# The tail of a decoder layer in eight stages of two token tiles instead of four stages of four

## The diff under test

The tail has eight stages of two tiles. VectorE sums the first tile of a stage and TensorE the second, so eight tiles go to each engine. Loads are of 2 MB, each with a semaphore of its own; stores are of 256 KB. TensorE's sums go round four PSUM banks instead of two. The statistics of a stage are followed on VectorE by the scaling of the stage before, so that the last stage alone has its scaling right behind its own statistics.

```diff
--- before.py
+++ after.py
...
         s_x = [S[f"m_in{b}"] for b in range(XRING)]
         s_to = [S[f"m_to{r}"] for r in range(2 * YRING)]
         s_ss = [S["m_ss0"], S["m_ss1"]]
-        s_y8 = [S[f"m_y8{q}"] for q in range(4)]
+        s_y8 = [S[f"m_y8{q}"] for q in range(STAGES)]
 
         def scattered(engine, n):
             engine.wait_ge(s_to[n % (2 * YRING)], 16 * (n // (2 * YRING) + 1))
@@ -1367,14 +1367,14 @@
                         sp.dma_start(x2, x2_dram.rearrange("(t p) d -> p t d", p=P)).then_inc(S["m_x2"], 16)
                 for n in range(BLOCKS - 2 * YRING, BLOCKS):
                     scattered(sp, n)
-                for q in range(4):
-                    sp.dma_start(y8[:, 4 * q:4 * q + 4, :, :].rearrange("p t k d -> p (t k d)"),
-                                 y_dram.rearrange("(p n) d -> p (n d)", p=P)[:, q * TT * K_TOP * D:(q + 1) * TT * K_TOP * D]).then_inc(s_y8[q], 16)
+                for q in range(STAGES):
+                    sp.dma_start(y8[:, 2 * q:2 * q + 2, :, :].rearrange("p t k d -> p (t k d)"),
+                                 y_dram.rearrange("(p n) d -> p (n d)", p=P)[:, q * 2 * K_TOP * D:(q + 1) * 2 * K_TOP * D]).then_inc(s_y8[q], 16)
                 out_v = out.rearrange("(t p) d -> p t d", p=P)
-                for q in range(4):
-                    sp.wait_ge(S["m_final"], 4 * q + 4)
-                    sp.dma_start(out_v[:, 4 * q:4 * q + 4, :], acc[:, 4 * q:4 * q + 4, :]).then_inc(S["m_store"], 16)
-                sp.wait_ge(S["m_store"], 64)
+                for q in range(STAGES):
+                    sp.wait_ge(S["m_final"], 2 * q + 2)
+                    sp.dma_start(out_v[:, 2 * q:2 * q + 2, :], acc[:, 2 * q:2 * q + 2, :]).then_inc(S["m_store"], 16)
+                sp.wait_ge(S["m_store"], 16 * STAGES)
 
             @block.tensor
             def _(pe):
@@ -1495,17 +1495,17 @@
                     if i >= 3:
                         down(i - 3, at)
 
-                for q in range(4):
-                    t = 4 * q + 3
+                for q in range(STAGES):
+                    t = 2 * q + 1
                     pe.wait_ge(s_y8[q], 16)
-                    pe.wait_ge(S["m_base"], q + 1)
+                    pe.wait_ge(S["m_base"], q // 2 + 1)
                     if q == 0:
                         pe.wait_ge(S["m_xT"], PAIRS)
-                    if q >= 2:
-                        pe.wait_ge(S["m_final"], 4 * (q - 1))
-                    nc.tensor.matmul(ps[:, q % 2, 0:D], ident[:], acc[:, t, :], start=True, stop=False)
+                    if q >= 4:
+                        pe.wait_ge(S["m_final"], 2 * (q - 3))
+                    nc.tensor.matmul(ps[:, q % 4, 0:D], ident[:], acc[:, t, :], start=True, stop=False)
                     for k in range(K_TOP):
-                        last = nc.tensor.matmul(ps[:, q % 2, 0:D], ident[:], y8[:, t, k, :], start=False, stop=(k == K_TOP - 1))
+                        last = nc.tensor.matmul(ps[:, q % 4, 0:D], ident[:], y8[:, t, k, :], start=False, stop=(k == K_TOP - 1))
                     last.then_inc(S["m_total"], 1)
 
             @block.scalar
@@ -1591,9 +1591,9 @@
                                                  in_=yb[:, p % YRING, u, :], in_offset=None,
                                                  bounds_check=P * NT * K_TOP - 1, oob_is_err=False).then_inc(s_to[n % (2 * YRING)], 16)
 
-                for q in range(4):
+                for q in range(STAGES):
                     pool.wait_ge(S["m_var"], q + 1)
-                    nc.gpsimd.tensor_tensor(rstd[:, 4 * q:4 * q + 4], ve[:, 4 * q:4 * q + 4], power[:], ALU.pow).then_inc(S["m_rstd"], 1)
+                    nc.gpsimd.tensor_tensor(rstd[:, 2 * q:2 * q + 2], ve[:, 2 * q:2 * q + 2], power[:, 0:2], ALU.pow).then_inc(S["m_rstd"], 1)
 
             @block.vector
             def _(dve):
@@ -1671,31 +1671,28 @@
                     tiles = slice(4 * q, 4 * q + 4)
                     nc.vector.tensor_tensor(acc[:, tiles, :], acc[:, tiles, :], x2[:, tiles, :], ALU.add).then_inc(S["m_base"], 1)
                 dve.wait_ge(S["m_base"], 4)
-                for q in range(4):
-                    tiles, three = slice(4 * q, 4 * q + 4), slice(4 * q, 4 * q + 3)
-                    whole_of = [acc[:, t, :] for t in range(4 * q, 4 * q + 3)] + [ps[:, q % 2, 0:D]]
-                    dve.wait_ge(s_y8[q], 16)
-                    link(nc.vector.tensor_tensor(y8[:, three, 0:4, :], y8[:, three, 0:4, :], y8[:, three, 4:8, :], ALU.add))
-                    link(nc.vector.tensor_tensor(y8[:, three, 0:2, :], y8[:, three, 0:2, :], y8[:, three, 2:4, :], ALU.add))
-                    link(nc.vector.tensor_tensor(y8[:, three, 0, :], y8[:, three, 0, :], y8[:, three, 1, :], ALU.add))
-                    link(nc.vector.tensor_tensor(acc[:, three, :], acc[:, three, :], y8[:, three, 0, :], ALU.add))
-                    dve.wait_ge(S["m_total"], q + 1)
-                    for n_t, t in enumerate(range(4 * q, 4 * q + 4)):
-                        link.n += 1
-                        nc.vector.bn_stats(stats[:, t, :], whole_of[n_t]).then_inc(S["r_dve"], 1)
-                    dve.wait_ge(S["r_dve"], link.n)
-                    for t in range(4 * q, 4 * q + 4):
-                        link.n += 1
-                        nc.vector.bn_aggr(mv[:, t, :], stats[:, t, :]).then_inc(S["r_dve"], 1)
-                    dve.wait_ge(S["r_dve"], link.n)
-                    nc.vector.tensor_scalar(ve[:, tiles], mv[:, tiles, 1], EPS, None, ALU.add).then_inc(S["m_var"], 1)
-                    dve.wait_ge(S["m_rstd"], q + 1)
-                    for n_t, t in enumerate(range(4 * q, 4 * q + 4)):
-                        nc.vector.tensor_scalar(acc[:, t, :], whole_of[n_t], mv[:, t, 0:1], rstd[:, t:t + 1],
-                                                ALU.subtract, ALU.mult).then_inc(S["m_final"], 1)
+                for q in range(STAGES + 1):
+                    if q < STAGES:
+                        t = 2 * q
+                        dve.wait_ge(s_y8[q], 16)
+                        link(nc.vector.tensor_tensor(y8[:, t, 0:4, :], y8[:, t, 0:4, :], y8[:, t, 4:8, :], ALU.add))
+                        link(nc.vector.tensor_tensor(y8[:, t, 0:2, :], y8[:, t, 0:2, :], y8[:, t, 2:4, :], ALU.add))
+                        link(nc.vector.tensor_tensor(y8[:, t, 0, :], y8[:, t, 0, :], y8[:, t, 1, :], ALU.add))
+                        link(nc.vector.tensor_tensor(acc[:, t, :], acc[:, t, :], y8[:, t, 0, :], ALU.add))
+                        dve.wait_ge(S["m_total"], q + 1)
+                        link.last_of(nc.vector.bn_stats(stats[:, t + u, :], (acc[:, t, :], ps[:, q % 4, 0:D])[u]) for u in range(2))
+                        link.last_of(nc.vector.bn_aggr(mv[:, t + u, :], stats[:, t + u, :]) for u in range(2))
+                        nc.vector.tensor_scalar(ve[:, t:t + 2], mv[:, t:t + 2, 1], EPS, None, ALU.add).then_inc(S["m_var"], 1)
+                    if q:
+                        t = 2 * (q - 1)
+                        dve.wait_ge(S["m_rstd"], q)
+                        for u in range(2):
+                            nc.vector.tensor_scalar(acc[:, t + u, :], (acc[:, t, :], ps[:, (q - 1) % 4, 0:D])[u], mv[:, t + u, 0:1],
+                                                    rstd[:, t + u:t + u + 1], ALU.subtract, ALU.mult).then_inc(S["m_final"], 1)
 
 
 SHARED = I_SHARED // I_MOE
+STAGES = NT // 2
 BLOCKS = 192
 assert BLOCKS >= NT * K_TOP + E - 1 and BLOCKS % 2 == 0
 PAIRS = BLOCKS // 2
```

More of the change, by code:

```diff
@@ L1306, in mixture @@
                                 "m_in0 m_in1 m_in2 m_in3 m_in4 m_in5 m_T m_xT m_U m_R m_Th m_Q m_D m_pick m_goal m_Y "
-                                "m_to0 m_to1 m_to2 m_to3 m_to4 m_to5 m_acc m_base m_total m_y80 m_y81 m_y82 m_y83 m_var m_rstd m_final m_store")
+                                "m_to0 m_to1 m_to2 m_to3 m_to4 m_to5 m_acc m_base m_total m_y80 m_y81 m_y82 m_y83 m_y84 m_y85 m_y86 m_y87 m_var m_rstd m_final m_store")
         s_x = [S[f"m_in{b}"] for b in range(XRING)]
```

## What the kernel has to compute

```python
def _layernorm(x, axis=-1, eps=1e-05):
    m = jnp.mean(x, axis=axis, keepdims=True)
    v = jnp.var(x, axis=axis, keepdims=True)
    return (x - m) / jnp.sqrt(v + eps)
...
        routed, _ = jax.lax.scan(body, jnp.zeros_like(xf), (up_w, down_w, combine.T))
        shared = relu2(xf @ shared_up_w) @ shared_down_w
        return (routed + shared).reshape(B, S, Hd)
...
    x = _layernorm(x + _L0_ffn_ref(x, ...), axis=-1)
```

## The kernel as it stood

| what | value |
|---|---|
| median of 3 runs | 1508.13 us (1506.97 to 1513.87) |
| the profiled execution, its own time | 1507.8 us |
| its span | 1506.0 us |
| mean granted clock of TensorE | 0.918 |
| busy over the span: TensorE, VectorE, ScalarE, GpSimd | 82%, 61%, 52%, 33% |
| loads of the tail, `w_flat<-y_dram` | 4 of 4096.0 KB, 26.0 us from issue to landing (median) |
| the tail, from the issue of its first load to the end of the span | 1443.06 to 1506.0 us |

### One profiled run, no edit

How to read it: one execution, slowest core, us unless ns; L and a number is a source line. 1 busy time by engine, 2 the same in 40 slices (tenths; PEclk the granted TensorE clock), 3 DMA queues, 4 the chain that set the end, 5 groups by cost and what they waited for, 6 DMA issues and landing times. The chain is left out here.

```text
span 1506.0 us, 22573 instructions
## 1 busy us (share of the span) xinstructions
PE 1228.6 (82%) x6688; PEld 630.3 (42%) x6688; DVE 919.5 (61%) x3619; ACT 785.7 (52%) x1497; POOL 500.3 (33%) x429
## 2 busy tenths in 40 slices
PE   3548799999999999999999985887970699999933
PEld 2331343344333334333332341222550588888822
DVE  2309588766878677778768879942500355455447
ACT  1351456765666665666666663675320366656600
POOL 1523104120223300223300000477760277777720
PEclk9875799999999999999999997999895799999967
DMA  7597105332325402324411120244999977777475
GB/s 267 170 294 221 42 1 141 91 88 87 88 70 133 144 15 73 87 80 123 130 43 33 44 58 1 82 155 154 364 374 355 315 235 236 235 235 238 131 294 223
DMA packets 141673, 231.54 MB, mean 154 GB/s; under 512 B 22874, under 2 KB 121317, under 8 KB 139504
## 3 DMA queue, kind: packets, MB, share of 16 engines
q1 hardware_dynamic: 119520, 172.66, 37.5%
q0 software_dynamic: 17408, 42.00, 7.5%
q10 hardware_dynamic: 4624, 15.41, 3.1%
HBM read 143.00 MB, written 95.37 MB: 158 GB/s over the span
## 5 line engine op out<-in xcount | busy, mean ns | idle before, releaser
L1123 ACT ACTIVATE probs<-ps 128x512 f32<-128x512 f32 (+1 forms) x832 | 472.0, 600 | 278.8 <-PE ps L906 276.9
L859 PE MATMUL ps<-k_flat,q_aug 96*128 96x401 bf16 (+1 forms) x1024 | 332.6, 352 | 54.9 <-DVE mx L868 31.7
L868 DVE CUSTOM_DVE_ANT_0 ps<-ps,spare 128x401 f32<-128x401 f32 (+1 forms) x512 | 280.1, 605 | 130.7 <-PE ps L859 129.2
L906 PE MATMUL ps<-q_aug,k_flat 99*128 99x512 bf16 (+1 forms) x832 | 315.6, 389 | 38.6 <-ACT probs L1123 14.2
L868 DVE CUSTOM_DVE_ANT_0 ps<-ps,bias 128x401 f32<-128x401 f32 (+1 forms) x512 | 280.1, 605 | 86.4 <-PE ps L859 85.2
L859 PEld LDWEIGHTS ps<-k_flat,q_aug 96*128 96x128 bf16 x1024 | 100.7, 99 | 337.1 <-DVE mx L868 233.3
L1590 POOL DMA_INDIRECT y_dram<-qk,goals x192 | 190.8, 994 | 120.5 <-ACT qk L1565 77.8
L919 PE MATMUL ps<-probs,v_aug 128*17 128x512 f32 (+1 forms) x1664 | 223.1, 609 | 0.9 <-ACT probs L1123 0.5
L906 PEld LDWEIGHTS ps<-q_aug,k_flat 99*128 99x128 bf16 (+1 forms) x832 | 81.9, 100 | 175.6 <-ACT probs L1123 108.3
L868 DVE DVE_READ_ACCUMULATOR2_ANT mx<- 128x1 f32 x1024 | 145.1, 142 | 0.0
L1656 DVE SCALAR_TENSOR_TENSOR spare<-columns,of_block,arena 128x64 f32<-128x64 f32 x384 | 86.4, 280 | 80.0 <-DMA arena<-xs_dram 80.0
(11 more groups left out here) (257 smaller groups left out, 1406.0 us busy)
## 6 DMA issues: line engine op xcount, KB each, us to landing
arena<-xs_dram SPq DMA_DIRECT2D x192, 192.0 KB
k_flat<-k_dram SPq DMA_DIRECT2D x16, 1200.8 KB, 8.5
w_flat<-y_dram SPq DMA_DIRECT2D x4, 4096.0 KB, 26.0
arena<-in_mask SPq DMA_DIRECT2D x16, 800.5 KB, 5.0
xs_dram<-no_row SPq DMA_DIRECT2D x64, 192.0 KB, 2.5
k_dram<-parts SPq DMA_DIRECT2D x24, 384.0 KB, 4.2
w_flat<-in_up_w SPq DMA_DIRECT2D x32, 256.0 KB, 8.8
w_flat<-in_down_w SPq DMA_DIRECT2D x16, 512.0 KB, 8.8
```

What stands on the lines that cost most here:

```text
L859: nc.tensor.matmul(ps[:, n % MAX_BANKS, 0:w], q_aug[0:ROWS, group % SLOTS, j, t * P:(t + 1) * P], k_aug[0:ROWS, group % SLOTS, j, c0:c0 + ...
L868: nc.vector.tensor_tensor_reduce(out=ps[:, n % MAX_BANKS, 0:w], in0=ps[:, n % MAX_BANKS, 0:w], in1=bias[z % 2][:, t, c0:c0 + w], scale=1.0 ...
L906: last = nc.tensor.matmul(ps[0:w, bk, :], k_aug[:, group % SLOTS, j, k * P:k * P + w], q_aug[:, group % SLOTS, j, :], start=not masked, st ...
L1123: nc.scalar.activation(probs[0:KW[k], n % PRING, :], ps[0:KW[k], score_bank(n), :], ACT.Exp, scale=HD ** -0.5).then_inc(S["s_exp"], 1)
```

## Measured

Change in run time: -0.61%.

| | kernel before | with the change |
|---|---|---|
| median | 1508.55 us (1503.79 to 1517.65, 16 runs) | 1499.16 us (1495.39 to 1507.91, 16 runs) |
| ratio to before | | 0.9939, 95% interval 0.992 to 0.9958 |
| span of the profiled execution | 1506.0 us | 1497.9 us |
| tail: from the issue of its first load to the end of the span | 62.94 us | 54.23 us |
| the last scaling ends, after that issue | 59.24 us | 51.58 us |

The kernel is 0.6% faster. The tail is worked out from the traces (1506.0 - 1443.06 and 1497.9 - 1443.67); between the two profiled executions it took 8.7 us less, more than the 8.1 us between their spans, since the work ahead of it ended 0.6 us later with the change.

A forecast was written before the change was run, and what follows sets the result against it. VectorE was taken to bound the tail: first statistics end at 1458.1, seven stages of 5.0 us reach 1493, last power and scaling 1494.2 to 1495, span 1498.3 instead of 1506.0. Predicted 1500.8 us, range 1497.5 to 1504.5.

The forecast's parts named there:

- VectorE bounds the tail before: Tail before the change: VectorE, at 11.83 us a stage, ends last, and the span closes 3.7 us after it.
- Eight stages of about 5.0 us on VectorE: VectorE's tail: 2.9 us of sums, 1.2 of statistics, 0.9 of scaling a stage; eight stages 40 us against 47.
- The first load near 1450.3, a slow first sum on TensorE, VectorE's first statistics about 1457: Tail's start: half a load takes about 4.85 us, TensorE's first sum 6.6 us, and VectorE's first statistics wait for it.
- TensorE keeps its clock through gaps of half a microsecond: TensorE's eight tail sums: short gaps should keep its clock up, as it stood at 1.00 after 3.1 us of idleness.
- the strongest way to be slower: Tail: TensorE stays at clock 0.58, 7.1 us a tile, ending at 1507; time about 1515 us; slower given 0.04.
- The transfers give little more: Tail's end: last load still lands near 1487, then 4.2 us of TensorE and 3.2 of statistics, power and scaling.
- the last store: Tail's end: with a smaller store the span ends near 1498.3, after the last scaling at 1494.2 to 1495.
- within half a per cent: Whole kernel: the outcome that the time changes by no more than 0.5%, given a chance of 0.51.
- faster: Whole kernel: the outcome that the time falls by over 0.5%, given a chance of 0.45.
- what follows the last load: Tail's end: 4.2 us of TensorE at full clock, then 3.2 us of statistics, power and scaling.
- VectorE's earlier start: Tail's start: VectorE begins on half a load, which lands near 1450.3 instead of 1455.15.

## Looking back

### Why the prediction was right, and where it was not

The main cause of the gain: the tail had been set by VectorE and is now set by the loads. Before, VectorE took 11.8 us for four tiles, and the last load had landed 3.75 us before VectorE came to it. The change brings VectorE to 4.82 us for two tiles, 9.65 for four, below the pace of the loads (4.9 us for most loads of 2 MB, 5.3 on average). The last load lands about as late as before, 44.3 us after the first issue against 43.7, and behind it stands one small stage, 9.9 us to the end of the span. The tail goes from 62.9 to 54.2 us: 7.7 us because the last scaling ends earlier, 1.05 because the store behind it is half as large. The time goes from 1508.55 to 1499.16 us.

**VectorE bounds the tail before.** Right. The chain that ended last lay on VectorE and its waits for GpSimd's power through all four stages of the kernel before.

**Eight stages of about 5.0 us on VectorE.** Right, with 4.82 measured. Two parts of the change make that number, and the gain stands on both. With each stage scaled behind its own statistics again, and nothing else undone, VectorE's stage took 5.74 us and the tail 58.8 us. With TensorE summing four tiles and VectorE twelve again, and nothing else undone, VectorE took 11.6 us for two stages instead of 9.65, and the tail 60.0 us.

**The first load near 1450.3, a slow first sum on TensorE, VectorE's first statistics about 1457.** Right: 1450.87, 7.1 us where 6.6 had been said, and 1458.06, with everything 0.6 us later than in the kernel before. By the Trainium skill, page "DMA: Bandwidth & Descriptors", section "Anatomy of one DMA", a transfer takes 2.0 us and its bytes over 436 GB/s. Worked out from that page as an estimate, 2 MB take 6.8 us and 4 MB 11.6. The page's fit is of loads that GpSimd issues; here SyncE issues them, and the traces show 7.2 and 12.1, 0.4 and 0.5 us more.

**TensorE keeps its clock through gaps of half a microsecond.** Right, though the gaps were longer: the granted clock was 1.00 from 1457.8 to 1492.2 us, with idle times of up to 2.23 us in it. So the strongest way to be slower (7.1 us a tile, as at the granted clock of 0.58 in the kernel before, and 1515 us) did not come about.

**"The transfers give little more".** The step was sized rightly, but the prediction built its sum on VectorE's chain and put the transfers second. Measured, they come first, by a little: VectorE waits 1.23 us for the last sum of TensorE, which waits 2.11 us for the last load. Two runs show it. With TensorE kept busy before the first load, its first sum took 4.2 instead of 7.1 us, VectorE's chain ran ahead, and the tail stayed at 54.1 us. With seven of the eight loads halved on top of that (the other half of the rows were not fetched), and the same instructions on VectorE, TensorE and GpSimd, it fell to 50.2 us. That the transfers come first hangs on two late loads: had every load landed 4.9 us behind the one before, VectorE would have been last and the tail about 1.2 us shorter, an estimate from the trace with the change.

**The size.** The prediction was 1500.8 us. Its steps do not quite agree: 1498.3 for the end of the span is 7.7 us less than 1506.0, it says 7.5, and 1500.8 is 7.3 less than 1508.13. Measured were 1499.16 us, 9.4 us less between the medians (0.9939, interval 0.992 to 0.9958); the tail shows 8.7 of them, and the rest is within the spread of the runs. The last scaling ended as forecast, 51.6 us after the first issue where 51.1 to 51.9 had been said, but in part by luck. From its first statistics to its last VectorE needed 33.0 us of its own instead of seven times 5.0; its wait of 1.23 us for the sum behind the last load, which the forecast left out, and TensorE's slower first sum made up for most of the difference. The mis-sized term is the last store. After the last scaling the prediction left 3.3 to 4.1 us (1498.3 less 1495 or 1494.2); a store of 256 KB closed the span in 2.65 us, where one of 512 KB had taken 3.70. The forecast lay just under half a per cent, and "within half a per cent" (0.51) stood ahead of "faster" (0.45); the measured gain is 0.61%, and with the store at 2.65 us the forecast too would have passed half a per cent.

**What the prediction did not price** is the size of the stages by itself. It counted what follows the last load (4.2 us of TensorE, 3.2 of statistics, power and scaling), but as a limit and not as a gain; of smaller stages it named VectorE's earlier start and a smaller last store. In the traces the finer stages are worth as much as either of the other parts, because what follows the last load is one stage of everything. With four stages of four tiles, the tiles still divided eight to eight, the scaling still behind the next sums, and a PSUM bank for each of TensorE's sums, the last load landed at 43.45 us, but TensorE then needed 8.1 us instead of 4.2, VectorE 5.1 instead of 3.0 to the end of the last scaling, and the end of the store 3.8 instead of 2.65: 60.5 us in all. Undoing the order costs 4.6 us (about 6 with a first sum of TensorE as slow as with the change, an estimate), the division 5.8, the size of the stages 6.3, together about twice the 8.7 that all three brought. They don't add up because the tail ends with the later of two clocks: each part undone puts VectorE, or the work behind the last load, back in front.

One run taught only its own mistake: with four stages and two pairs of banks TensorE waited 3.83 us for VectorE to scale the stage before last, and the tail took 67.0 us. Scaling behind the next sums frees a PSUM bank later, so such an order wants another bank or two.

Not shown: the kernel with the change was not timed on the two chips of the experiments, where the kernel before took 1515.6 and 1515.5 us. The runs are compared by their tails, one trace each; how much the tail of one kernel varies was not measured, and the first sum of TensorE alone varied by 1.4 us. Between most of the runs the intervals of the timed ratios overlap.

### What to carry to other kernels

When a tail is a pipeline of loads, sums and a scaling, follow two clocks: the busiest engine's work for a stage, and the landing of the last load with one whole stage of all engines behind it. Cut the first by moving work to an idle engine and by issuing the next stage's work in front of what waits, the second by smaller stages; a gain on one stops where the other begins (here 1.2 us apart). Give every part its own run with only it undone, since their costs overlap.

### What the runs showed that had not been expected

GpSimd's power of 128x2 took 1.62 us in the first stage with the change, where it ran beside VectorE's addition of 1024 with both inputs in SBUF, and 0.79 us in the other seven, where it ran beside the scalings. With each stage scaled behind its own statistics, so that VectorE stood still meanwhile, it took 0.70. The addition itself was as long as elsewhere (1.22 us). The Trainium skill, page "GPSIMD Engine Reference", section "Specifications", says that GpSimd's interfaces to SBUF are shared with VectorE and contended by VectorE's instructions with two inputs there. These numbers agree. Here it cost nothing, as the power was not awaited until the next sums were done.

TensorE's first sum behind an idle stretch of 12 us took 7.1 us with the change and 5.7 us (1457.63 to 1463.3) in the run that only put the scaling back, with nothing changed ahead of it. The granted clock over the sum was 0.57 in the one (1450.8 to 1457.8) and 0.73 in the other (1457.6 to 1463.2). Why it rose sooner there stays open.

The loads do not land at an even pace: with TensorE kept busy, the second one came 6.4 us after the first (1461.13 to 1467.53) and the last one 6.1 us after the one before it, where those between came 4.9 us apart. The first of these gaps lies ahead of the first store (1473.83), so the stores don't explain it. In it the queue moved 433 GB/s, as fast as elsewhere, and in the last one 344, with the DMA engines' share at 1.00 or more in both. The causes stay open. With the change it is the fifth and the last load (6.4 and 6.3 us), and in the kernel before the last of 4 MB came 12.2 us after the third, where the others were 9.7 apart.
